# First cross-attention: staging places, key stores, and where the turned mask is asked for and converted

**Profile.** How to read it: one execution, slowest core, us unless ns; L and a number is a source line. 1 busy time by engine, 2 the same in 40 slices (tenths; PEclk the granted TensorE clock), 3 DMA queues, 4 the chain that set the end, 5 groups by cost and what they waited for, 6 DMA issues and landing times.

```text
span 2135.4 us, 41096 instructions
## 1 busy us (share of the span) xinstructions
PE 1979.0 (93%) x14188; PEld 1292.9 (61%) x14188; DVE 1407.9 (66%) x1973; ACT 1299.4 (61%) x2133; POOL 1168.7 (55%) x1145
## 2 busy tenths in 40 slices
PE   6899999899997759999999999999999999987888
PEld 2655444555453544676666776677666776665866
DVE  4577674578884964777677677757767777654513
ACT  2477775377775852776677676747667676653311
POOL 3778885778783000476575675637566576571000
PEclk9999999999998859999999999999999999997659
DMA  8622325734422451000000000200000000002000
GB/s 298 177 59 53 63 95 191 193 84 97 87 42 90 156 206 40 9 9 7 0 7 7 7 7 0 87 8 9 0 7 7 7 7 7 0 0 98 1 0 10
DMA packets 63571, 119.44 MB, mean 56 GB/s; under 512 B 7900, under 2 KB 48111, under 8 KB 57711
## 3 DMA queue, kind: packets, MB, share of 16 engines
q1 hardware_dynamic: 63474, 118.19, 19.4%
HBM read 95.89 MB, written 22.28 MB: 55 GB/s over the span
## 4 chain that ended last, share of the span: by engine, by line
PE 72%; DVE 4%; ACT 3%; issue 2%; DMA 1%; ACTq 0%; SPq 0%; DVEq 0%
PE proj_bank L1252 23%; PE turn_bank L1341 12%; PE score_bank L1328 8%; PE proj_bank L1328 4%; PE proj_bank L1141 3%; PE score_bank L1101 2%; PE turn_bank L1126 2%; PE score_bank L1203 2%; PE turn_bank L1123 1%; PE score_bank L1369 1%; PE score_bank L1444 1%; PE proj_bank L420 1%; PE turn_bank L1492 1%; PE turn_bank L1238 1%; ACT RX L866 1%
## 5 line engine op out<-in xcount | busy, mean ns | idle before, releaser
L729 POOL TENSOR_TENSOR RV<-RV,RS 128x512 f32<-128x512 f32 x480 | 612.7, 1276 | 67.1 <-ACT RS L913 30.1
L1593 DVE CUSTOM_DVE_ANT_0 RS<-score_bank,RS 128x1024 bf16<-128x1024 f32 x256 | 306.8, 1216 | 106.5 <-PE score_bank L1101 103.1
L1845 DVE TENSOR_TENSOR RS<-RS,turn_bank 128x1024 f32<-128x1024 f32 (+1 forms) x288 | 314.0, 1155 | 56.1 <-PE turn_bank L1272 56.1
L729 POOL TENSOR_TENSOR RV<-RS 128x512 f32<-128x512 f32 x32 | 41.1, 1283 | 512.9 <-ACT RS L913 512.9
L913 ACT ACTIVATE RS<-RS 128x1024 f32<-128x1024 f32 (+1 forms) x288 | 288.8, 1003 | 5.2 <-DVE RS L1845 4.4
L1341 PE MATMUL turn_bank<-RS,RV 128*64 128x256 f32 x2176 | 257.8, 386 | 7.0 <-DVE OA L1834 7.0
L954 ACT ACTIVATE RS<-score_bank 128x1024 f32<-128x1024 f32 x192 | 179.4, 952 | 102.7 <-DVE WA L1822 52.0
L1252 PE MATMUL proj_bank<-RK,RX 128*128 128x128 f32 x2048 | 240.7, 276 | 1.1 <-issue 1.1
L1252 PEld LDWEIGHTS proj_bank<-RK,RX 128*128 128x128 f32 x2048 | 236.1, 192 | 9.0 <-issue 7.3
L1252 PE MATMUL proj_bank<-RX,RK 128*64 128x512 f32 x1024 | 230.3, 592 | 2.0 <-ACT RK L901 1.2
L1820 DVE TENSOR_TENSOR WA<-score_bank,WA 128x1024 f32<-128x1024 f32 (+1 forms) x160 | 178.8, 1118 | 63.4 <-PE score_bank L1328 57.9
(11 more groups left out here) (272 smaller groups left out, 3289.7 us busy)
## 6 DMA issues: line engine op xcount, KB each, us to landing
RX<-ctx_dram SPq DMA_DIRECT2D x32, 512.0 KB, 4.8
key_parts<-RK SPq DMA_DIRECT2D x32, 384.0 KB, 4.0
RS<-key_parts SPq DMA_DIRECT2D x32, 384.0 KB, 4.7
RX<-ctxT_dram SPq DMA_DIRECT2D x8, 1024.0 KB, 10.0
RS<-mask_dram SPq DMA_DIRECT2D x8, 1024.0 KB, 7.3
RS<-maskT_dram SPq DMA_DIRECT2D x8, 1024.0 KB, 6.5
RS<-key_parts SPq DMA_DIRECT2D x32, 256.0 KB, 4.7
context_normed<-RX SPq DMA_DIRECT2D x16, 512.0 KB, 3.7
```

Of the source, the lines that this page charges most:

```text
L729: pool.tensor_tensor(acc[:, u, :], bank_c(u, 0) if n == 1 else acc[:, u, :], bank_c(u, n), ALU.add)\
L1593: dve.tensor_tensor_reduce(unread[:, i % 2, :], [WIDE0, WIDE1][i % 2][:, :], maskb[:, t, c * 1024:(c + 1) * 1024], 1.0, NEG, ALU.add, ALU. ...
L1845: dve.tensor_tensor(x, x, TP[0][:, S:2 * S].unsqueeze(1).broadcast_to(list(x.shape)), ALU.add)\
```

**Timings so far.**

| | before |
|---|---|
| median of three runs | 2137.98 us |
| profiled execution | 2137.17 us, span 2135.4 us |
| PE busy | 1979.0 us (93%) |
| VectorE busy | 1407.9 us (66%) |
| ScalarE busy | 1299.4 us (61%) |
| GpSimd busy | 1168.7 us (55%) |
| key_parts<-RK stores | 32 of 384.0 KB, median 4.0 us to landing |
| first slices of PE, in tenths (53 us each) | 6 8 9 9 9 9 9 8 9 9 9 9 7 |

**Computes.**

```
x = x + L0_xattn(layernorm(x), ctx, ctx, mask)

def L0_xattn(query, key, value, mask):        # 16 heads of 16 columns, float32
    q, k, v = proj(query, Wq, bq), proj(key, Wk, bk), proj(value, Wv, bv)
    scores = einsum('bhqd,bhkd->bhqk', q, k) / sqrt(16)
    scores = where(mask[:, None] == 0, -1e9, scores)
    p = softmax(scores, axis=-1)
    return einsum('bhqk,bhkd->bhqd', p, v) joined over heads @ Wo.T + bo
```

**Change tried.** The query's parts get places of their own in PT; the key groups alternate between two sets of places (RK and OA), and both column halves of a group lie side by side, so that a store holds 1024 keys, 768 KB, and there are 16 instead of 32. ScalarE no longer waits for the query's stores, PE's first two key steps no longer wait for the query's splits, and a key place is waited for only from its second use on. Mask pieces 0 to 3 are asked for and converted at other steps; turned pieces 4 and 5 are asked for behind the first head's keys, 6 and 7 behind the second head's, and each is converted after maximum 1, 3, 5 or 7 of the first head. The last exponent step of a head uses bank 0 instead of 1 (EXP_BANK), and a head's first step puts the turned mask in its bank before it waits for the maxima's rows. The row bo and the unread outputs of the maxima move to other places. Left out below: names, semaphores and the same renaming at other lines.

```diff
@@ -31,13 +31,14 @@
 KEY_SLOTS = 4
 MAX_STEPS = 8
 FIRST_MAX_AT = 7
-PIECES_ASKED = (((2, 3), (4,), (5,), (6,)), ((), (2, 3), (4,), (5,)))
-PIECES_AT = (((0, 1), (2,), (3,), (4,)), ((), (0, 1), (2,), (3,)))
+PIECE_AT = {4: 0, 6: 1, 14: 2}
+PIECE_ASKED = {2: 2, 3: 3}
+TURNED_PIECES = {1: 4, 3: 5, 5: 6, 7: 7}
 EXP_STEPS = 16
 MAX_AT = {1: (1,), 2: (2,), 4: (3,), 5: (4,), 7: (5,), 8: (6,), 10: (7,)}
 OUT_TAKEN_AT = 5
 EXP_AHEAD = 4
-EXP_BANK = (0, 1, 2) * 5 + (1,)
+EXP_BANK = (0, 1, 2) * 5 + (0,)
 PLACED_BY_ACT = (4, 8, 12)
 NKC = (S2 + S) // P
 NKT = (NKC + 3) // 4
...
@@ -129,11 +131,16 @@
         keyS = RS[:, 0:8192].bitcast(BF16).rearrange("p (u k) -> p u k", u=KEY_SLOTS)
         qryS = RK[:, 4096:4608].bitcast(BF16).rearrange("p (u k) -> p u k", u=KEY_SLOTS)
         expS = [PT[:, i, :] for i in range(4)] + [RK[:, 4608 + 512 * i:5120 + 512 * i] for i in range(4)]
-        unread = RS[:, 14336:15360].bitcast(BF16).rearrange("p (u k) -> p u k", u=2)
+        unread = [v.bitcast(BF16) for v in (OA[:, 14:16, :].rearrange("p h k -> p (h k)"), RK[:, 6656:7168])]
         identb = QR[:, 0:64].bitcast(BF16)
         msplit = QR[:, 64:96].bitcast(BF16).rearrange("p (t c) -> p t c", t=QT)
         QD, QX = QR[:, 0:S], QR[:, S:2 * S]
-        parts = RK[:, 4096:7168].bitcast(BF16).rearrange("p (s g k) -> p s g k", s=4, g=3)
+        parts = [v.bitcast(BF16).rearrange("p (m g k) -> p m g k", m=DC, g=3)
+                 for v in (RK[:, 4096:7168], OA[:, 0:12, :].rearrange("p h k -> p (h k)"))]
+
+        def part(i, e, g):
+            return parts[i % 2][:, e % 2, g, e // 2 * 512:e // 2 * 512 + 512]
+        qparts = PT[:, 0:3, :].rearrange("p a k -> p (a k)").bitcast(BF16).rearrange("p (m g k) -> p m g k", m=DC, g=3)
         rest = RK[:, 7168:8192].rearrange("p (s k) -> p s k", s=2)
         val = RV[:, :].rearrange("p (k d) -> p k d", d=D)
         maskb = RS[:, 8192:12288].bitcast(BF16).rearrange("p (t k) -> p t k", t=QT)
...
@@ -490,8 +494,7 @@
 
                     for m in range(DC):
                         sp.wait_ge(qa_out, (m + 1) * 5)
-                        sp.dma_start(qry_parts[m].rearrange("g p k -> p g k"), parts[:, 2 + m, :, :]).then_inc(qa_d, 16)
-                    sp.wait_ge(qa_d, 32)
+                        sp.dma_start(qry_parts[m].rearrange("g p k -> p g k"), qparts[:, m, :, :]).then_inc(qa_d, 16)
 
                 if b:
                     sp.wait_ge(taps, TAP_END[0] + ONE)
...
@@ -500,15 +503,17 @@
                 sp.dma_start(kB[:, bass.ds(TAU - 1 + b, 1), :, :], a["BC"][bass.ds(b, 1), :, :, :]
                              .rearrange("b p h n -> p b h n")).then_inc(scan_in, 16)
                 for i in range(NPK // 4):
-                    for n in PIECES_ASKED[b][i]:
-                        mask_piece(n)
-                    for e in range(4):
-
-                        sp.wait_ge(kp_l, b * NPK + i * 4 + e + 1 + 2)
-                        sp.dma_start(key_parts[bass.ds(b, 1), e % 2, :, :, bass.ds(i * 1024 + (e // 2) * 512, 512)]
-                                     .rearrange("b g p k -> p (b g) k"), parts[:, e, :, :]).then_inc(kp_d[e], 16)
-                for e in range(4):
-                    sp.wait_ge(kp_d[e], 64 * b + 64 + 16)
+                    for m in range(DC):
+                        if i * DC + m in PIECE_ASKED:
+                            mask_piece(PIECE_ASKED[i * DC + m])
+                        sp.wait_ge(kp_l, b * NPK + i * 4 + DC + m + 1 + 2)
+                        sp.dma_start(key_parts[bass.ds(b, 1), m, :, :, bass.ds(i * 1024, 1024)]
+                                     .rearrange("b g p k -> p (b g) k"), parts[i % 2][:, m, :, :]).then_inc(kp_d[i % 2][m], 16)
+                if b == 0:
+                    sp.wait_ge(qa_d, 32)
+                for m in range(DC):
+                    for s_ in range(2):
+                        sp.wait_ge(kp_d[s_][m], 16 * (2 * b + 2))
 
                 def head_in(h, u):
 
...
@@ -524,9 +529,12 @@
                                      .rearrange("m g p k -> p (m g) k").broadcast_to([16, hi, S])).then_inc(ks_in[u], 16)
 
                 head_in(0, 0)
-                for n in range(sum(PIECES_ASKED[b], (0, 1))[-1] + 1, 8):
-                    mask_piece(n)
-                for h in range(1, KEY_SLOTS):
+                mask_piece(4)
+                mask_piece(5)
+                head_in(1, 1)
+                mask_piece(6)
+                mask_piece(7)
+                for h in range(2, KEY_SLOTS):
                     head_in(h, h)
                 load(BOR, "bo", sela_in)
                 if b == B - 1:
...
@@ -771,19 +779,19 @@
             act.wait_ge(cols_in, 48)
             ln_sqrt(0)
             ln_evac(0)
-            act.wait_ge(qa_d, 32)
             for b in range(B):
 
                 for i in range(NPK // 4):
                     def high(e):
                         act.wait_ge(kp_mm, b * NPK + i * 4 + e + 1)
-                        act.wait_ge(kp_d[e], (b * 4 + i + 1) * 16)
-                        act.activation(parts[:, e, 0, :], RB[e][:, :], ACT.Identity,
+                        if e < DC and b * 2 + i // 2:
+                            act.wait_ge(kp_d[i % 2][e], (b * 2 + i // 2) * 16)
+                        act.activation(part(i, e, 0), RB[e][:, :], ACT.Identity,
                                        bias=cols[:, C_BK + e % 2:C_BK + e % 2 + 1]).then_inc(kp_h, 1)
 
                     def middle(e):
                         act.wait_ge(kp_r, b * NPK + i * 4 + e + 1 + 4)
-                        act.activation(parts[:, e, 1, :], rest[:, e % 2, :], ACT.Copy).then_inc(kp_m, 1)
+                        act.activation(part(i, e, 1), rest[:, e % 2, :], ACT.Copy).then_inc(kp_m, 1)
 
                     high(0)
                     high(1)
...
@@ -1073,6 +1080,8 @@
                     for e in range(4):
                         if b and i == 0 and e == 2:
                             post_project(pe, b - 1)
+                        if b == 0 and i == 0 and e >= 2:
+                            pe.wait_ge(qa_out, 5 * (e - 2) + 1)
                         pe.wait_ge(kp_r, b * NPK + i * 4 + e + 1)
                         for c in range(DC):
                             mm = pe.matmul(RB[e][:, :], WA[:, 0, c, (e % 2) * P:(e % 2 + 1) * P],
...
@@ -1113,8 +1122,6 @@
                 def exponents(h, u, n):
 
                     g = b * H + h
-                    if n == 0:
-                        pe.wait_ge(a_rows, g + 1)
                     bank = EB[EXP_BANK[n]]
                     if n in PLACED_BY_ACT:
                         pe.wait_ge(a_placed, g * len(PLACED_BY_ACT) + PLACED_BY_ACT.index(n) + 1)
...
@@ -1122,6 +1129,8 @@
                         pe.wait_ge(a_exp, g * EXP_STEPS + bank_left_at(n) + 1 + EXP_AHEAD)
                         pe.matmul(bank, identb, maskT[:, 2 * n:2 * n + 2, :].rearrange("p k q -> p (k q)"),
                                   start=True, stop=False, skip_group_check=True)
+                    if n == 0:
+                        pe.wait_ge(a_rows, g + 1)
                     for k in range(2):
                         mm = pe.matmul(bank[:, k * S:(k + 1) * S],
                                        keyS[:, u, (2 * n + k) * P:(2 * n + k + 1) * P], qryS[:, u, :],
...
@@ -1559,21 +1568,19 @@
                     dve.wait_ge(taps, TAP_END[0] + ONE)
                     dve.sem_inc(waited, 1)
                 for i in range(NPK // 4):
-                    for n in PIECES_AT[b][i]:
-                        mask_taken(b, n)
                     for e in range(4):
+                        if i * 4 + e in PIECE_AT:
+                            mask_taken(b, PIECE_AT[i * 4 + e])
                         if b and i == 0 and e == 2:
                             added(dve, b - 1, b - 1, YA)
                         dve.wait_ge(kp_h, b * NPK + i * 4 + e + 1)
                         dve.wait_ge(kp_l, b * NPK + i * 4 + e + 1)
                         dve.scalar_tensor_tensor(out=rest[:, e % 2, :], in0=RB[e][:, :],
                                                  scalar=cols[:, C_BK + e % 2:C_BK + e % 2 + 1],
-                                                 in1=parts[:, e, 0, :], op0=ALU.add, op1=ALU.subtract)\
+                                                 in1=part(i, e, 0), op0=ALU.add, op1=ALU.subtract)\
                             .then_inc(kp_r, 1)
-                for n in range(PIECES_AT[b][-1][-1] + 1, 8):
-                    mask_taken(b, n)
-                dve.wait_ge(mask_ready, 8 * b + 8)
-                dve.sem_inc(waited, 1)
+                mask_taken(b, 3)
+                dve.wait_ge(mask_ready, 8 * b + 4)
 
                 def tile_stat(e, t):
                     if t == 0:
...
@@ -1584,15 +1591,17 @@
                     dve.wait_ge(tile_st, e * 4 + t + 1)
                     dve.bn_aggr(cmv[:, e * 4 + t, :], cstats[:, e % 4, t, :]).then_inc(tile_ag, 1)
 
-                def maxima(h, e=None):
+                def maxima(h, e=None, pieces={}):
```

(20 more changed lines are left out.)

**After the run.** Faster: a run takes 1.1% less time than it did.

The changed kernel takes 2115.11 us (median of four, 2111.63 to 2116.37) against 2138.46 us of the kernel before, a ratio of 0.9888 with a 95% interval of 0.9871 to 0.9905. That is 23 us faster, inside the range that was given.

What follows compares the result with a forecast made beforehand. The prediction took PE to bound the heads and waits on transfers the prologues; 11 (first batch) + 10 (second batch) + 8 (heads) = 29 us of 2138, so 2109 us, range 2096 to 2122.

Steps and rivals of the forecast that it cites:

- 21 us of the gain into the prologues: Prologues of both batches: net about 11 us less in the first and about 10 us less in the second.
- the term: Heads: bank 0 asks for an exponent one step older, saving up to 11 us over 32 heads, counted as 8.
- PE paces the keys, the last low part near 50: First prologue: without ScalarE's waits, PE paces the keys, 3.60 us per group, eight groups, about 28 us from near 18.
- Two of the waits: First prologue: ScalarE's waits until 29.15 (query parts) and 41.34 (first group's stores) both go with separate places.
- The last piece delays the first head by 1 to 2 us: First head's maxima: of four turned pieces between them three fit; the last delays the head 1 to 2 us.
- 10 us forecast: Second prologue: key stage about 7 us sooner and new conversion order about 3 us more, net about 10 us.
- the 7 forecast: Second batch's key stage: without the 4.46 us reuse wait and smaller others, it ends about 7 us sooner.
- The 3 us from the new order of the conversions: Second batch: DVE no longer converts a turned piece before its first maximum, for about 3 us more.
- The way to 2145 us: Slower case: mask pieces slow keys, conversions hold DVE, each head's first step waits 0.5 us; about 2145; slower 0.04.

**Why the prediction was right on the time and wrong on its parts.**

**The main cause.** The prediction put 21 us of the gain into the prologues (keys projected, split, stored and read back ahead of each batch's heads) and 8 into the heads, and forecast 2109 us; it came to 2115.11 us. The larger part came from one number: the last exponent step of a head uses bank 0, which was read one step earlier than bank 1. That number alone in the old kernel took it from 2138.93 to 2124.54 us, 14.4 us, and with the old bank put back the new kernel took 14.1 us more. All other edits together made 9.7 us (2129.23 us with the old bank).

**Heads: the mechanism was right, the term was mis-sized.** The prediction took PE's recorded wait for ScalarE, 5.0 us in 14 heads, as the upper bound, 11 us for 32 heads, and counted 8. Measured was a head of 14.82 us with bank 1 and 14.33 us with bank 0: 0.49 us, not the 0.36 of 5.0 / 14. (Another 1.3 us of what the heads gave between the two traces is one wait of PE for VectorE that only the kernel before has, in its second batch.) The recorded idle time starts at the modelled end of the matmul ahead, so it was no upper bound. In the kernel before, PE's order of time at the end of a head reads:

```profile
302.56 0.38 PE L1123 MATMUL proj_bank<-RK,QR 128*128 128x512 bf16 x1
302.78 0.38 PE L1126 MATMUL proj_bank<-RK,RS 128*128 128x256 bf16 x2
303.47 0.39 PE L1123 MATMUL turn_bank<-RK,QR 128*128 128x512 bf16 x1 [0.31 <-ACT RK L816]
```

A row lasts 0.38 us, but the next one starts 0.22 us later when nothing holds it. From 302.78 to 303.47 are 0.69 us, so the wait cost 0.69 - 0.22 = 0.47 us and not the 0.31 of the bracket. The same start to start in the new kernel is 0.22. The Trainium skill ("TensorE: Matmul & The Clock Gate", section "Step-by-step: what each phase is for") says that one matmul's drain overlaps the fill of the next, so that a stream is spaced closer than a single one lasts; this trace agrees, with 0.22 against the modelled 0.38.

**First prologue: "PE paces the keys, the last low part near 50" missed one wait.** Two of the waits went as forecast: ScalarE's first split moved from 29.15 to 20.99 us, and PE ran its eight groups without a gap to 46.70. But the last low part (GpSimd's piece of the last key step) ended at 55.05 us: a 1 MB mask piece was asked for just ahead of a 768 KB store, which took 8.7 us to landing, and ScalarE stood 3.59 us for that store two groups later. The prediction put such waits, for a place in its second use, at nothing. With the piece asked for behind the store, the store took 5.3 us, the wait was gone in both batches and the kernel took 2105.71 us, 9.4 us less. The last low part then ended at 52.42, so about half of what "near 50" was short by remains and is not explained by this wait. By the starts of the same instructions the two prologues gave 18.9 us in that trace and 10.3 in the changed kernel's, against the 21 forecast: most of what the forecast of the prologues was too high by is this store.

**"The last piece delays the first head by 1 to 2 us" was too small.** The four turned mask pieces were now converted between the first head's maxima, the last of them after the last maximum. From the first score to the turned maxima the first batch took 24.9 us instead of 19.8. The conversion after the last maximum is 1.2 us of that. Then GpSimd, released by that same conversion, ran its memset and copies beside VectorE's four small operations on the maxima, which took 3.3 us instead of 0.7. PE stood 3.95 us meanwhile, where the kernel before has 0.31. With the memset held until VectorE had split the maxima, the four operations took 0.7 us again and the stretch 21.5 us. The Trainium skill ("SBUF — State Buffer", section "SBUF: two separate sides") says that VectorE, in a two-port mode or with two inputs in SBUF, shares one pair of ports with GpSimd, and that whichever starts first has it for the whole instruction; the rows agree, each slow operation ending within 0.04 us of a GpSimd instruction, though the first of them is recorded 0.05 us ahead of the memset. The last 1.4 us went at PE's lower clock: from the first to the last score of the first head PE took 20.35 us instead of 18.93, as the granted clock was 0.50 (1.2 GHz) from 66.4 to 71.5 us, behind 4.77 us without work (in the kernel before 0.56, from 77.8 to 81.6 us only, behind 3.84). This comes and goes with the execution: with the old bank put back it is missing. Behind the 3.95 us gap the granted clock was 0.53 from 91.3 to 96.8 us, near its lower level, and the next exponent steps started 0.43 us apart instead of 0.22.

**Second prologue: 10 us forecast, 3.9 found.** The key stage kept the same late store (3.21 us of ScalarE), so from the first batch's sums to the second batch's first score it gave 3.3 us of the 7 forecast; with the mask piece asked for behind the store it gave 7.8. The 3 us from the new order of the conversions shrank to 0.7, by the same GpSimd memset: from the first score to the turned maxima it was 24.3 us before, 23.7 after, and 21.4 with the memset held back. The place between the maxima was right all the same: with the four turned pieces converted ahead of the maxima the new kernel took 2132.54 us, 17.4 us more, since the last two pieces were converted at 78.70 and 81.75 us, the first score standing at 66.29. Behind it stands a further limit: holding the memset back brought the first batch's sums 4.4 us sooner and the second's not at all, as VectorE then stood 6.70 us for the first context tile instead of 3.41, and the time, 2113.35 us, cannot be told from that of the changed kernel.

**The way to 2145 us did not come about.** The prediction named three things that could have made the kernel slower: keys slowed by the mask pieces asked for behind them, VectorE held for transfers between its maxima, and each head's first step waiting for the last exponent. The first head's keys were no slower behind the new requests (7.8 us from their first request to the first score in both kernels, first batch), VectorE waited for no transfer between the first head's maxima, and PE's waits in the first batch's heads came to 0.3 us in all, so no head's first step stood for the last exponent.

**Not in the sum: 2.9 us went again behind the second batch's heads.** From the sums to the next block's projection the kernel before took 19.7 us, the new one 22.6. With bank 1 put back the stretch took 20.1 us, with bank 0 alone in the old kernel 22.1, so most of it goes with the bank. The output projection's first row, before and after, in PE's order of time:

```profile
663.54 1.13 PE L382 MATMUL score_bank<-WA,RS 128*128 128x256 f32 x4 [3.96 <-DVE RS L398]
```

```profile
639.02 2.08 PE L388 MATMUL score_bank<-WA,RS 128*128 128x256 f32 x4 [5.36 <-DVE RS L404]
```

In the new kernel VectorE's multiplication ahead of it took 1.36 us and the operation behind that 1.26, where the old one has 0.81 and 0.41; they end within 0.3 us of GpSimd operations of 2.80 and 1.26 us. So PE stood 1.4 us longer, and its first four matmuls took 2.08 us instead of 1.13, at a granted clock of 0.50 where the old kernel began with 0.83; the second four took 2.08 in both. That a head 0.5 us shorter only shifts VectorE against GpSimd's row of scan operations is argued from these rows and was not tried.

**Two errors of opposite sign.** The prologues were forecast 10.7 us too high and the heads about 6 to 8 us too low, and the loss behind the heads was left out: 29 - 10.7 + 7.6 - 2.9 = 23.0, by the starts of the same instructions in both traces. That the sum came so near is luck, as the first two errors have separate causes and happen to cancel for the most part. Such starts in one execution are good to a few us only: in the trace with bank 0 alone in the old kernel, whose first prologue is that of the kernel before, the first maxima were turned at 102.94 us instead of 97.67.

**What stays open.** The staging places and the larger stores were not tried apart. With the turned pieces converted ahead, the changed kernel took 2132.54 us, where bank 0 alone in the old kernel took 2124.54; so the rest of the change pays only with the new place of the conversions, at least as long as those pieces are asked for behind the keys.

**What to carry to other kernels.**

Where PE is the limit and matmuls are pipelined, read a wait from start to start, against the same pair of rows without a wait: the idle time in the bracket leaves out what the pipeline would have overlapped. Before removing a wait for a buffer, look at what else stands ahead of its transfer in the same queue: here one 1 MB request moved behind a store was worth 9 us. And where an event releases two engines at once, look whether the long work slows the short work that the critical path needs; holding the long work back is worth something only if no other wait stands close behind, as one did here.

**What the runs showed of the hardware.**

VectorE operations on 128 x 2 values took 0.17 us alone and 0.53 to 1.19 us beside GpSimd's memset, copies and two-input operations. A 768 KB store asked for behind another of its size and 1 MB of mask took 8.7 us to landing, where the one ahead of the mask took 4.4; with the mask asked for behind both, the two took 5.3 and 3.5 us.
